# A graph network on one core: VectorE's order of type sums, one-hots and sort marks

### What is the reference?

```python
# layer 2
w = segment_sum(edge_vals[:, None] * v[edge_col], edge_row)     # three passes
alpha = sum(w * v, axis=0); new_v = w - alpha * v - beta_prev * v_prev2
beta = sqrt(sum(new_v * new_v, axis=0)); v = new_v / beta
out = relu(einsum('knf,kfd->nd', Vs, weights))
# layer 4
m = relu(concatenate([x[src], emb[edge_type]], -1) @ msg_W.T + msg_b)
agg = segment_sum(m, dst) / clip(deg, 1.0)[:, None]
h = x + agg @ upd_W.T + upd_b
out = layer_norm(h) * ln_g + ln_b
```

### Which lines change?

In the first Krylov pass the setting up of the second sort's column tiles and marks runs ahead of the wait for H's turning and of H's scaling; the reading of the counts becomes a function of its own that runs behind it. In the message rounds `add_types(i)` runs ahead of `make_hots(i + 2)`.

```diff
             dve.wait_ge(S("norm2_root"), 1)
             o(v.reciprocal(col("t2"), col("t1")))
-            dve.wait_ge(S("group_turned"), NG)
-            o(v.tensor_scalar(H, H, col("t2"), None, ALU.mult))
             for j in range(1, 4):
...
                 o(v.scalar_tensor_tensor(place2, code, 0.0, place2, ALU.is_equal, ALU.mult))
+
+            def read_counts():
+
                 dve.wait_ge(S("spare_results_made"), 1)
                 o(v.tensor_copy(column_count, SM[0:COPIES, 0:MC]))
                 signal("spare_results_read")
...
+            column_tiles()
+            mark_sources()
+            dve.wait_ge(S("group_turned"), NG)
+            o(v.tensor_scalar(H, H, col("t2"), None, ALU.mult))
+            read_counts()
             for j in range(3):
-                if j == 0:
-                    column_tiles()
-                    mark_sources()
                 for b in range(CH):
...
             for i in range(ROUNDS):
+                add_types(i)
                 if i + 2 < ROUNDS:
                     make_hots(i + 2)
-                add_types(i)
```

### What did one profiled run look like?

One profiled execution on the slowest core, in us unless ns is written; L12 is line 12 of the kernel. 1 busy time (PEld: TensorE's weight loads), 2 busy tenths in 40 slices (PEclk: granted clock), 3 DMA queues, 4 the chain that ended last, 5 costly groups with the idle time before them and its releaser, 6 DMA issues.

```text
span 6011.0 us, 72052 instructions
## 1 busy us (share of the span) xinstructions
PE 3511.0 (58%) x22522; PEld 2177.5 (36%) x22523; DVE 3982.2 (66%) x5453; ACT 1906.5 (32%) x2559; POOL 3841.9 (64%) x2523
## 2 busy tenths in 40 slices
PE   1322222222245557762335777789999967777777
PEld 0322222222212212222332222344444546666666
DVE  5898898888869879992998999252210144444444
ACT  1000000000034369982445999300111032222223
POOL 0488888888888889997888996002444045555553
PEclk6555555555567689995557999899999989888888
DMA  9522222222279534333994343667567623333343
GB/s 410 157 1 1 1 1 1 1 1 1 1 238 352 198 96 108 105 85 102 312 317 132 102 108 97 206 232 255 192 229 256 234 82 101 96 100 96 100 99 72
DMA packets 516365, 792.09 MB, mean 132 GB/s; under 512 B 293293, under 2 KB 428060, under 8 KB 478488
## 3 DMA queue, kind: packets, MB, share of 16 engines
q1 hardware_dynamic: 345974, 746.55, 38.2%
q0 software_dynamic: 164128, 41.46, 8.3%
q10 hardware_dynamic: 6146, 2.68, 0.2%
HBM read 605.93 MB, written 165.26 MB: 128 GB/s over the span
## 4 chain that ended last, share of the span: by engine, by line
PE 27%; DVE 23%; issue 20%; POOL 15%; DMA 5%; ACT 4%; SPq 1%; another core or an unknown queue 1%; DVEq 0%; POOLq 0%; ACTq 0%
PE PS L753 16%; POOL edge_weight_and_count L682 15%; DVE tiles L1745 7%; PE PS L1113 5%; DVE feature_major L1685 5%; DVE tiles L1738 4%; DMA tiles<-edge_weight_and_count 3%; PE PS L1129 3%; DVE feature_major L2062 2%; ACT feature_major L1457 1%; DVE tiles L2053 1%; DMA copies_then_records<-edge_count 1%; PE PS L930 1%; DVE tiles L2051 1%; DVE tiles L2052 1%
## 5 line engine op out<-in xcount | busy, mean ns | idle before, releaser
L703 POOL DMA_INDIRECT sorted_edges<-record_slot,place_slot x784 | 1597.6, 2038 | 279.0 <-issue 238.4
L682 POOL DMA_INDIRECT edge_weight_and_count<-weight_and_count,target x784 | 1234.1, 1574 | 447.9 <-issue 245.1
L741 POOL DMA_INDIRECT feature_major<-message_table,copies_then_records x576 | 642.6, 1116 | 671.1 <-PE PS L1113 303.6
L753 PE MATMUL PS<-tiles,node_major 128*128 128x448 f32 (+1 forms) x2100 | 818.6, 548 | 15.1 <-ACT node_major L1218 10.3
L753 PE MATMUL PS<-tiles 128*64 128x392 f32 (+1 forms) x3200 | 631.6, 516 | 281.2 <-DVE tiles L1745 279.7
L797 PE MATMUL PS<-consts,key_slot 128*128 128x128 f32 x798 | 198.8, 426 | 1005.3 <-DVE target L1560 571.7
L1745 DVE SCALAR_TENSOR_TENSOR tiles<-tiles,copies_then_records 128x1568 f32<-128x1568 f32 (+1 forms) x400 | 699.2, 1785 | 20.5 <-issue 10.2
L1685 DVE SCALAR_TENSOR_TENSOR feature_major<-tiles,s,feature_major 128x1600 f32<-128x1600 f32 (+3 forms) x384 | 679.4, 1843 | 35.8 <-ACT tiles L1279 29.7
L2048 DVE TENSOR_TENSOR tiles<-lane_row,edges 128x1280 f32<-128x1280 f32 x144 | 214.8, 1492 | 627.4 <-PE PS L1113 602.7
L1113 PE MATMUL PS<-tiles,feature_major 128*128 128x128 f32 x2880 | 474.8, 311 | 255.8 <-ACT feature_major L1457 255.4
L722 POOL DMA_INDIRECT paired_edges<-copies_then_records,edges x232 | 228.7, 986 | 602.7 <-issue 411.6
(11 more groups left out here) (356 smaller groups left out, 5023.5 us busy)
## 6 DMA issues: line engine op xcount, KB each, us to landing
tiles<-edge_weight_turned SPq DMA_DIRECT2D x72, 1568.0 KB
tiles<-edge_count SPq DMA_DIRECT2D x72, 1568.0 KB
tiles<-edge_weight_and_count SPq DMA_DIRECT2D x48, 1600.0 KB
edge_weight_and_count<-feature_major SPq DMA_DIRECT2D x48, 1568.0 KB, 39.4
copies_then_records<-edge_count SPq DMA_DIRECT2D x192, 392.0 KB
tiles<-edge_weight_and_count SPq DMA_DIRECT2D x48, 1536.0 KB
feature_major<-types_and_sources SPq DMA_DIRECT2D x144, 384.0 KB
edge_weight_turned<-copies_then_records SPq DMA_DIRECT2D x48, 768.0 KB
```

The lines of the kernel that those rows point to most:

```text
L682: nc.gpsimd.indirect_dma_start(out=edge_d, out_offset=bass.IndirectOffsetOnAxis(ap=idx[:, s, a:a + 1], axis=0), in_=pay[:, s, a, :], in_of ...
L703: nc.gpsimd.indirect_dma_start(out=rec_d, out_offset=bass.IndirectOffsetOnAxis(ap=place_slot[:, s, a:a + 1], axis=0), in_=rec_slot[:, s, a ...
L741: nc.gpsimd.indirect_dma_start(out=msg[i % GATHERED][:, a, :], out_offset=None, in_=table_d, in_offset=bass.IndirectOffsetOnAxis(ap=rec[:, ...
L753: return nc.tensor.matmul(out_ap, lhsT, rhs, start=start, stop=stop)
```

### How fast was the old version?

| what | value |
|---|---|
| time, median of 3 | 6010.84 us (5992.76 to 6032.03) |
| profiled execution: its own time, its span | 6013.13 us, 6011.0 us |
| busy over the span: TensorE, VectorE, ScalarE, GpSimd | 3511.0, 3982.2, 1906.5, 3841.9 us |
| rounds, 5200 to 5400 us: TensorE, VectorE, GpSimd busy | 151.35, 86.89, 116.77 of 200 us |
| rounds, 5200 to 5400 us: granted clock of TensorE, DMA share | 0.89, 0.38 |
| first Krylov pass, 3850 to 3950 us: TensorE, VectorE busy | 100.00, 7.86 of 100 us |
| same stretch: granted clock, DMA share | 1.00, 0.82 |
| gathers of the rounds (L741) | 576, mean 1116 ns |
| VectorE idle ahead of scaling H (L1789) | 115.9 us, ended by TensorE's turning of H |

### Did it help?

Run time went down by 2.4%.

The changed kernel takes 5853.71 us, the median of 10 executions (5841.0 to 5933.93), against 6008.05 us for the kernel before in the same sessions: a ratio of 0.9757, 95% interval 0.9726 to 0.9788. Ratios here are of means, without the executions that ran over 1.5% above their kernel's fastest (here the one of 5933.93 us). The forecast was 5707 us. The change is worth half of what was forecast.

The account below looks back on a forecast made before the run. TensorE sets the pace and waits for VectorE, with GpSimd's gathers as the bound on the gain: 6010.8 - 285 (rounds) - 18.6 (marks in the first Krylov pass) = 5707 us, range 5635 to 5770.

Parts of the forecast that it names:

- TensorE's wait for the bent messages goes: Message rounds: TensorE's wait for ScalarE's bend of VectorE's sum, 255.4 us, 1.8 us in each of 141 rounds, goes.
- The rounds then gain 255 to 285 us: Message rounds: closing the wait saves 255.4 us at the present clock; 285 us was taken for the forecast.
- GpSimd bounds a round only by its pace, 5.7 us for four gathers: Message rounds: four gathers of 1.116 us and four gaps of about 0.32 us make GpSimd's bound 5.7 us a round.
- The rounds take some 8.4 us, so at most 380 us can be gained: Message rounds: against GpSimd's 5.7 us, a round now takes some 8.4 us, so at most 380 us in all.
- The clock may rise: Message rounds: with the gaps closed the clock, 0.89, may rise as where TensorE was always busy (1.00).
- The marks' wait of 18.6 us goes whole: First Krylov pass: TensorE's 18.6 us wait for marks goes, as they are made inside VectorE's idle 115.9 us.
- The other side, gathered rows that come late: Message rounds: VectorE blocks on late gathered rows, TensorE waits 0.3 us a round more, 6054 us; chance of slower 0.02.

### Why the prediction fell short

The change made the kernel faster by 154 us where 304 were forecast. The main cause: the order of VectorE's work was worth the expected time, but the new order lets GpSimd's indirect gathers run on without a pause, and such runs hold TensorE up. TensorE's idle time ahead of the type terms (the products whose sums VectorE adds to the gathered rows) rose from 29.3 to 205.8 us; with plain loads of the same size in place of the gathers it was 1.3 us. That took back over half of the gain.

- *TensorE's wait for the bent messages goes.* Right. Its 255.4 us at the scatter fell to 0.2 us. VectorE's addition came early and waited 7.5 us in all, and no wait of TensorE for the one-hots shows.
- *The rounds then gain 255 to 285 us.* This step failed. With plain loads in place of the gathers, the rounds took 994.7 us in the old order and 719.2 us in the new one: 275.5 us, the size that was forecast, of which 250.5 were idle time of TensorE and 25.0 shorter matmuls at a higher clock. With the gathers they took 1106.5 and 983.8 us: 122.7. The rounds with gathers are thus 111.8 us longer in the old order and 264.6 us in the new one. In the new order 204.5 of this is idle time of TensorE and 60.1 longer matmuls. In the old order only 31.1 is idle time and 80.8 longer matmuls: the granted clock stood at its lower level for 246 us with gathers and for 48 us without, and why is not shown.
- *GpSimd bounds a round only by its pace, 5.7 us for four gathers.* This is the reasoning that missed: an effect of the gathers on TensorE was put at nothing. They were taken as a supplier that is far enough ahead, and they were: VectorE hardly waited for rows. But they act on TensorE without any wait in the program. While GpSimd gathered, products recorded as done were signalled late: the copy of the type sums started over 0.3 us after the recorded end in 89 of 144 rounds, against 3 before. With gathers left out after six rounds it was 1, and a round fell from 6.88 to 5.17 us. It is not a single gather that does it. Of four signals that TensorE sends in a round, from the seventh round on, late were 3 of 71 whose products met no gather, 2 of 110 that met the first or second of an unbroken run, 48 of 130 at the third, and 179 of 233 at the fourth or a later one (correlation in one trace). In the old order GpSimd waited 303.6 us on TensorE for free buffers, its runs had four gathers in 133 of 144 cases, and it mostly paused where the type terms run; in the new order it waited 138.9 us, and 44 of 88 runs were longer than four.
- *What the old profile showed of this.* The kernel before has one longer run: its first 24 gathers, 4858.87 to 4892.37 us, fill the six buffers without a pause. There TensorE was held up too: VectorE's one-hots wait for products recorded as done at 4877.81 and start 18.0 us later. The prediction passed over these lines:

```profile
4876.32 1.49 PE L1113 MATMUL PS<-tiles,feature_major 128*128 128x128 f32 x6
4888.01 0.59 PE L1108 MATMUL PS<-attention_sum,tiles 96*128 96x128 bf16 x4 [10.20 <-issue]
...
4895.81 1.49 DVE L2048 TENSOR_TENSOR tiles<-lane_row,edges 128x1280 f32<-128x1280 f32 x1 [24.66 <-remote]
```

- *The rounds take some 8.4 us, so at most 380 us can be gained.* Too long: the mean is 7.74 us. The most that GpSimd's pace allowed to be saved was therefore 144 x (7.74 - 5.7), about 290 us. The 285 us were chosen below the 380, not added up, and would have needed rounds of 5.76 us, with gathers almost without a pause: the very state in which they hold TensorE up. That pace also bounds what can come back: with gathers of 1.132 us and pauses of 0.30 us a round takes 5.73 us even if nothing is held up, so of the 264.6 us about 164, 143 x (6.88 - 5.73), is an estimate of what ending the hold-up alone could return.
- *The clock may rise.* It did, from 0.89 of full speed to 0.94 in 5200 to 5400 us, but TensorE was still not always busy (160.68 of 200 us). With plain loads it was busy throughout and the granted clock stayed at 1.00, the higher of its two levels.
- *The marks' wait of 18.6 us goes whole.* Right: it is 0.0 us, and the pass is 21.0 us shorter, 144.86 instead of 165.84. With the new order in the rounds alone the pass took 165.80 us; the total was 5858.27 us against 5853.71, a difference that the intervals don't resolve.
- *The other side, gathered rows that come late.* Not seen: of VectorE's 7.5 us before the additions, 4.5 were for gathered rows.

Two other causes were tried and fell as the main one. Without most of the loads of types and sources a round still took 6.55 us with 100 late starts; without TensorE's loads of tile offsets it took 6.53 us with 54. Both are a third of a microsecond below 6.88, some 50 us over the stage; two traces of the same rounds differ by 0.16 us (6.72 and 6.88), so a small share of either is not excluded. Neither came near the 5.0 of plain loads.

The Trainium skill, DMA: Bandwidth & Descriptors, section SWDGE vs HWDGE vs iDMA, says that GpSimd writes the descriptors of its own transfers, plain and indirect, into on-chip memory, a path that SyncE's transfers don't use. A hold-up by that path as such is not what the runs show: with plain loads that GpSimd issued no start was late, at 565 ns each against 1132 ns for a gather. Which property of the gather holds TensorE up (the reading of the row numbers, its longer work on GpSimd, or rows spread over the whole table) stays open, and so does whether TensorE's work or only its signals came late.

### What carries over to other kernels?

When an engine's wait is closed, ask not only which supplier comes next but which work will then run together, or without a pause, as it rarely did before. A mean over the stage hides such a collision; look in the old profile for the few places where it already happens, as with the 24 gathers at the start of the rounds here. Here the test was cheap: replace the gathers by plain loads of the same size, in both orders, and read off what the order is worth (275.5 us) and how much longer the rounds are with gathers (111.8 and 264.6 us). And where a waiting engine starts well after the recorded end of the matmul that releases it, take the start as the truth, and look at what else ran in the gap.

### What was not expected of the hardware?

GpSimd's indirect gathers slow TensorE though TensorE has next to no wait for gathered rows: 6.88 us a round with them, 5.02 us with plain loads that GpSimd issues, 5.03 us with plain loads from SyncE, at 113, about 150 and 150 GB/s. A gather alone hardly does it: 2 of 110 signals were late beside the first or second of an unbroken run, 179 of 233 beside the fourth or a later one. In one long case, in the kernel without register loads, products recorded as done at 5532.39 us were signalled at 5537.85, behind five back-to-back gathers.
